# Eight-core graph network kernel: finer signals around the transposed norm tiles, and a new step order

### What does this kernel compute?

```python
h = relu(layernorm(x)); x = x + elu(softmax(mask(leaky(s1 + s2.T))) @ (h @ w))          # layer 0
h = relu(layernorm(x)); x = x + relu(heads_softmax(mask(q @ k.T / sqrt(32))) @ v) @ Wo  # layer 1, 8 heads
h = relu(layernorm(x)); x = x + elu(per-head softmax(mask(leaky(s_i + s_j))) @ (h @ W)) # layer 2, 8 heads
h = relu(layernorm(x)); c = heads_softmax(mask(q @ k.T / sqrt(32))) @ v                 # layer 3, 8 heads
gate = sigmoid([c, h] @ Wg.T + bg); x = x + gate * h + (1 - gate) * c
```

### Which lines change?

VectorE signals each of the four normalised tiles by itself, and the first transposes (`ht:v.0`) wait tile by tile. The products `v0`, `vp`, `qk` and `rows` wait for each half of the transposed rows just ahead of the multiplication that reads it. The table of steps, the choices of MOVERS and EDGES and the DELAY of every engine are new, GpSimd's among them. The work of each step stays as it is. The first lines of both tables and all the rest of the diff:

```diff
 TABLE = """
-ht:0.0 stats:0 norm:0 ht:0.1 w0:0 v0:0.0 v0:0.1 mask:0 v0:0.2 v0:0.3 stats:1 s2:0 ht:1.0 norm:1 e:0.0 ht:1.1 v0:1.0
-v0:1.1 mask:1 v0:1.2 e:0.1 v0:1.3 e:0.2 tr:0.0 tr:0.1 e:0.3 s2:1 pv0:0.0 tr:0.2 e:1.0 pv0:0.1 e:1.1 tr:0.3 elu:0.0
-pv0:0.2 pv0:0.3 tr:1.0 e:1.2 elu:0.1 elu2:0.0 tr:1.1 elu2:0.1 pv0:1.0 stats:2 tr:1.2 pv0:1.1 pv0:1.2 ht:2.0 ht:2.1
-ad:0 maskt:0.0 norm:2 qk:2.0.0 e:1.3 elu:1.0 qk:2.0.1 elu2:1.0 vp:2.0 tr:1.3 pv0:1.3 wa:0 elu:1.1 sc:2.0 elu2:1.1
-vp:2.1 sc:2.1 tr:2.0 stats:3 qk:2.1.0 sc:2.2 sc:2.3 sc:2.4 sc:2.5 tr:2.1 sc:2.6 tr:2.2 qk:2.1.1 tr:2.3 sc:2.7 tr:2.4
...
+stats:0 w0:0 ht:0.0 norm:0 ht:0.1 v0:0.0 v0:0.1 stats:1 mask:0 v0:0.2 v0:0.3 s2:0 e:0.0 norm:1 ht:1.0 ht:1.1 e:0.1
+mask:1 e:0.2 v0:1.0 v0:1.1 v0:1.2 tr:0.0 v0:1.3 e:0.3 s2:1 tr:0.1 pv0:0.0 tr:0.2 e:1.0 e:1.1 pv0:0.1 tr:0.3 pv0:0.2
+elu:0.0 e:1.2 pv0:0.3 elu:0.1 elu2:0.0 tr:1.0 tr:1.1 bias:0 elu2:0.1 maskt:0.0 stats:2 ad:0 pv0:1.0 pv0:1.1 tr:1.2
+pv0:1.2 norm:2 e:1.3 ht:2.0 ht:2.1 elu:1.0 qk:2.0.0 qk:2.0.1 vp:2.0 elu2:1.0 tr:1.3 wa:0 pv0:1.3 elu:1.1 sc:2.0
+maskt:0.1 elu2:1.1 vp:2.1 sc:2.1 stats:3 tr:2.0 qk:2.1.0 sc:2.2 sc:2.3 sc:2.4 sc:2.5 tr:2.1 sc:2.6 qk:2.1.1 tr:2.2
...
 """
...
 MOVERS = {
     0: "aaaa",
-    1: "aadd",
-    2: "aaddaadaadadadddaadaaaddaddaaada",
-    3: "daaaadadaaadddddaadaaaaaaaadaada",
-    6: "adaadddadadaadaadaaaaaaadaaaaada",
-    7: "aaaddaaadadaddaaaadaaaaaadddaada",
+    1: "dadd",
+    2: "aadaadaaadaaddaddaddaadaddaaadda",
+    3: "aaaaaadadaaaddaaaadaaaaaaaaaadaa",
+    6: "aaaaaaaaaaadddaaaaaaaaaaaddadada",
+    7: "aadaaaaadaaaddaaaddadaaadadaaaaa",
 }
 
-EDGES = {4: "daddaada", 5: "ddddaada"}
+EDGES = {4: "adaddada", 5: "adaddada"}
 
 DELAY = {
-    "act": {"sc": 4, "e": 2, "v0": 1, "rb": 1, "pc": 1, "ms": 4, "xa": 4, "vp": 2, "qk": 2, "gate": 1, "pv0": 1,
-            "stats": -1, "z2": 1, "y": -3, "ri": -2, "ad": -2, "ga": -1, "w0": 1, "cn": -2, "wa": -1, "maskt": 2},
-    "dve": {"mask": 5, "xp": 4, "elu2": 1, "bc": 3, "y": 1, "maskt": 4, "qk": 3, "xa": 7, "gate": 5, "cn": 6,
-            "no": 2, "v0": -1, "w0": -2, "pv0": 1, "rb": -1, "ms": -2, "cols": 2, "norm": -1, "wa": -2, "ad": -1,
-            "bias": 2, "z2": -1},
-    "pe": {"pv": 4, "mask": 2, "ad": 1, "ri": -1, "z2": -3, "ht": 1, "wa": -2, "e": 1, "cols": -1, "elu2": -3,
-            "cn": 1, "vp": 1, "no": 1, "w0": 1},
+    "pe": {"ad": 7, "bc": -1, "bias": 10, "cn": 2, "cols": 5, "e": 9, "elu": -1, "elu2": 1, "ga": 3, "gate": 1,
+            "ht": -1, "mask": 5, "maskt": -2, "ms": 2, "no": 6, "norm": 1, "pv": 4, "pv0": -1, "rb": -1, "ri": 10,
+            "rows": 2, "stats": 13, "vp": 1, "w0": -2, "xb": -1, "y": 2, "z2": 8},
+    "act": {"ad": 4, "bias": 4, "cn": -2, "cols": 6, "e": 6, "elu2": 13, "ga": 5, "gate": 8, "ht": -2, "mask": 11,
+            "maskt": 5, "ms": -3, "no": 1, "norm": 10, "pc": 1, "pv": 15, "pv0": -1, "qk": 1, "rb": 1, "ri": 14,
+            "rows": 4, "s2": -3, "sc": 4, "stats": -3, "v0": -2, "vp": 2, "w0": 1, "xa": 5, "xp": 2, "y": -1,
+            "z2": 10},
+    "dve": {"ad": 3, "bc": 2, "bias": 1, "cn": 11, "cols": 13, "e": 3, "elu": 1, "elu2": 1, "ga": 13, "gate": 11,
+            "ht": 6, "mask": 2, "ms": 9, "no": 1, "norm": 1, "pc": 1, "pv": -1, "pv0": -3, "qk": 3, "rb": 13,
+            "ri": 2, "rows": 1, "s2": -3, "stats": 2, "v0": -1, "vp": 12, "w0": 4, "wa": 1, "xa": 6, "xb": 13,
+            "xp": -3, "y": 2, "z2": 2},
+    "pool": {"ad": 8, "bc": -3, "bias": 4, "cn": -2, "cols": 7, "e": 7, "elu2": 11, "ga": 3, "gate": 15, "ht": -1,
+            "mask": 2, "maskt": -2, "ms": 13, "no": -3, "norm": 13, "pc": 5, "pv": 10, "pv0": 2, "qk": 7, "rb": 9,
+            "ri": 1, "rows": -2, "s2": 4, "sc": -2, "stats": 9, "tr": 11, "v0": 10, "vp": 7, "w0": 3, "wa": 13,
+            "xa": 2, "xb": 9, "xp": 13, "y": 4, "z2": 8},
 }
 
 
...
             if by == engine:
                 TOTAL[event] = TOTAL.get(event, 0) + 1
                 COUNT[event, step] = TOTAL[event]
+
+
+def portion(event, step, k, n):
+
+    return n * (COUNT[event, step] - 1) + k + 1
 
 
 def users(*kinds):
...
                 if kind == "norm":
                     dve.wait_ge(S["rstd_ready"], done("rstd_ready", ("stats", v)))
                     for t in range(NT):
-                        ins = vec.tensor_scalar(hn[g][:, t, :], x[g][:, t, :], mv[g][:, t, 0:1], rstd[g][:, t:t + 1],
-                                                op0=ALU.subtract, op1=ALU.mult)
-                    ins.then_inc(S["normed"], 1)
+                        vec.tensor_scalar(hn[g][:, t, :], x[g][:, t, :], mv[g][:, t, 0:1], rstd[g][:, t:t + 1],
+                                          op0=ALU.subtract, op1=ALU.mult).then_inc(S["normed"], 1)
                 if kind == "qk":
                     split_free(dve, step)
                     dve.wait_ge(S["hi_ready"], done("hi_ready", step))
...
                     last.then_inc(S["wa_made"], 1)
                 if kind == "ht":
                     j = step[2]
-                    pe.wait_ge(S["normed"], done("normed", ("norm", v)))
-                    for t in range(NT):
+                    for t in range(NT):
+                        if j == 0:
+
+                            pe.wait_ge(S["normed"], portion("normed", ("norm", v), t, NT))
                         last = nc.tensor.transpose(bank[:, P * t:P * t + P], hn[g][:, t, P * j:P * j + P], ident[:, :])
                     last.then_inc(S["ht_made"], 1)
                     if L > 0 and j == 1:
 
                         pe.wait_ge(w_loaded[L], 16 * W_LOADS[L])
-                if kind in ("v0", "vp", "rows", "qk"):
-                    pe.wait_ge(S["ht_ready"], done("ht_ready", ("ht", v, 1)))
                 if kind == "v0":
                     t = step[2]
                     pe.wait_ge(w0_loaded, 16)
                     pe.wait_ge(S["w0_ready"], done("w0_ready", ("w0", 0)))
                     for c in range(DC):
+                        pe.wait_ge(S["ht_ready"], done("ht_ready", ("ht", v, c)))
                         last = mm(bank[:, 0:D + 2], hts[:, c, P * t:P * t + P], w0_s[:, c, :],
                                   start=c == 0, stop=c == DC - 1)
                     last.then_inc(S["v_made"], 1)
...
                     for k in range(2):
                         t = 2 * step[2] + k
                         for c in range(DC):
+                            if k == 0:
+                                pe.wait_ge(S["ht_ready"], done("ht_ready", ("ht", v, c)))
                             last = mm(bank[:, D * k:D * k + D], hts[:, c, P * t:P * t + P], wv[:, c, :],
                                       start=c == 0, stop=c == DC - 1)
                     last.then_inc(S["v_made"], 1)
...
                     _, _, b, which = step
                     wp = w_s["qk"[which] + str(L)]
                     for c in range(DC):
+                        pe.wait_ge(S["ht_ready"], done("ht_ready", ("ht", v, c)))
                         last = mm(bank[:, :], wp[:, c, P * b:P * b + P], hts[:, c, :], start=c == 0, stop=c == DC - 1)
                     last.then_inc(S["qk_made"], 1)
                 if kind == "rows":
                     pe.wait_ge(S["wa_ready"], done("wa_ready", ("wa", 0)))
                     for c in range(DC):
+                        pe.wait_ge(S["ht_ready"], done("ht_ready", ("ht", v, c)))
                         last = mm(bank[0:40, :], wa[:, c, :], hts[:, c, :], start=c == 0, stop=c == DC - 1)
                     last.then_inc(S["rows_made"], 1)
                 if kind == "cols":
```

More of the change, by code:

```diff
@@ L70 @@
[L70 to L94, removed]
@@ L95 @@
-sc:7.24 tr:7.18 gate:6.1 sc:7.25 sc:7.26 pv:7.1 tr:7.19 tr:7.20 rb:7.0 tr:7.21 no:7.0 tr:7.22 sc:7.27 sc:7.28
-tr:7.23 tr:7.24 sc:7.29 tr:7.25 tr:7.26 sc:7.30 sc:7.31 pv:7.2 cn:7.0 tr:7.27 tr:7.28 ri:7.1 tr:7.29 tr:7.30 pv:7.3
-rb:7.1 tr:7.31 ga:7.0 ga:7.1 no:7.1 cn:7.1 gate:7.0 gate:7.1
+stats:0 w0:0 ht:0.0 norm:0 ht:0.1 v0:0.0 v0:0.1 stats:1 mask:0 v0:0.2 v0:0.3 s2:0 e:0.0 norm:1 ht:1.0 ht:1.1 e:0.1
+mask:1 e:0.2 v0:1.0 v0:1.1 v0:1.2 tr:0.0 v0:1.3 e:0.3 s2:1 tr:0.1 pv0:0.0 tr:0.2 e:1.0 e:1.1 pv0:0.1 tr:0.3 pv0:0.2
@@ new lines @@
+elu:0.0 e:1.2 pv0:0.3 elu:0.1 elu2:0.0 tr:1.0 tr:1.1 bias:0 elu2:0.1 maskt:0.0 stats:2 ad:0 pv0:1.0 pv0:1.1 tr:1.2
+pv0:1.2 norm:2 e:1.3 ht:2.0 ht:2.1 elu:1.0 qk:2.0.0 qk:2.0.1 vp:2.0 elu2:1.0 tr:1.3 wa:0 pv0:1.3 elu:1.1 sc:2.0
+maskt:0.1 elu2:1.1 vp:2.1 sc:2.1 stats:3 tr:2.0 qk:2.1.0 sc:2.2 sc:2.3 sc:2.4 sc:2.5 tr:2.1 sc:2.6 qk:2.1.1 tr:2.2
+sc:2.7 tr:2.3 sc:2.8 tr:2.4 tr:2.5 sc:2.9 tr:2.6 sc:2.10 sc:2.11 tr:2.7 sc:2.12 tr:2.8 pv:2.0 sc:2.13 sc:2.14 tr:2.9
+norm:3 tr:2.10 sc:2.15 tr:2.11 sc:2.16 ht:3.0 tr:2.12 sc:2.17 ht:3.1 ri:2.0 tr:2.13 tr:2.14 sc:2.18 sc:2.19 sc:2.20
@@ new lines @@
+tr:2.15 qk:3.0.0 tr:2.16 sc:2.21 sc:2.22 sc:2.23 tr:2.17 tr:2.18 qk:3.0.1 tr:2.19 sc:2.24 sc:2.25 tr:2.20 sc:2.26
+pv:2.1 tr:2.21 sc:2.27 tr:2.22 sc:2.28 sc:2.29 tr:2.23 tr:2.24 rb:2.0 tr:2.25 sc:2.30 sc:3.0 tr:2.26 tr:2.27 no:2.0
```

(24 more changed lines are left out.)

### Where does the old version spend its time?

The page is one execution under the profiler, slowest core; times in us unless marked ns, Lnnn a source line. Parts: engine busy times, 40 slices in busy tenths (PEclk is TensorE's granted clock), DMA queues, the critical chain, the costliest instruction groups (busy, mean ns, idle before and its releaser), DMA issues. The chain is left out here.

```text
span 335.0 us, 7451 instructions; the slowest of 8 cores (333.3 to 335.0 us)
## 1 busy us (share of the span) xinstructions
PE 296.8 (89%) x2652; PEld 223.2 (67%) x2652; DVE 256.5 (77%) x621; ACT 223.5 (67%) x527; POOL 76.9 (23%) x128
## 2 busy tenths in 40 slices
PE   0789977899999997999877899999977899999993
PEld 0658745666687676789645667579854576687773
DVE  2459884598898898998795498998959748887734
ACT  1147724499897688869685078765875949978821
POOL 2110311250000105537831010634864000000000
PEclk9999999799999999999999999999997999999998
DMA  6990003526350073000000430044000071800101
GB/s 135 287 298 2 2 1 64 125 45 146 66 124 3 1 166 87 0 3 4 4 2 0 108 81 0 3 95 97 2 2 0 0 164 36 182 2 31 34 2 63
DMA packets 14954, 20.68 MB, mean 62 GB/s; under 512 B 2371, under 2 KB 7750, under 8 KB 14918
## 3 DMA queue, kind: packets, MB, share of 16 engines
q1 hardware_dynamic: 14918, 20.20, 25.3%
HBM read 6.56 MB, written 1.05 MB: 23 GB/s over the span
## 5 line engine op out<-in xcount | busy, mean ns | idle before, releaser
L797 DVE CUSTOM_DVE_ANT_0 probs<-pscore,mask 128x512 f32<-128x512 f32 x128 | 84.2, 685 | 21.6 <-issue 18.5
L668 ACT ACTIVATE probs<-probs,shift 128x512 f32<-128x512 f32 x128 | 91.6, 718 | 12.2 <-DVE shift L797 12.0
L1039 PE MATMUL ptrans<-ident,probs 128*128 128x128 f32 x544 | 79.1, 276 | 7.7 <-ACT probs_t L677 4.7
L1039 PEld LDWEIGHTS ptrans<-ident,probs 128*128 128x128 f32 x544 | 62.6, 141 | 27.6 <-issue 11.9
L1032 PE MATMUL pscore<-stack 96*128 96x512 f32 x128 | 57.0, 485 | 5.1 <-DVE shift L797 2.9
L677 ACT ACTIVATE probs_t<-ptrans 128x512 f32<-128x512 f32 x82 | 47.4, 592 | 8.8 <-PE ptrans L1039 8.1
L1065 PE MATMUL pout<-probs_t,val 128*32 128x256 f32 x512 | 32.0, 392 | 1.3 <-ACT val L602 1.3
L402 DVE COPY probs_t<-ptrans 128x512 f32<-128x512 f32 x46 | 31.0, 684 | 2.7 <-PE ptrans L1039 2.6
L1032 PEld LDWEIGHTS pscore<-stack 96*128 96x128 f32 x128 | 22.8, 191 | 12.5 <-DVE shift L797 4.8
L1135 PE MATMUL ptrans<-part,edges 128*128 128x66 bf16 x768 | 25.7, 193 | 0.1
L1135 PEld LDWEIGHTS ptrans<-part,edges 128*128 128x128 bf16 x768 | 24.4, 97 | 1.9 <-issue 1.5
(11 more groups left out here) (136 smaller groups left out, 491.9 us busy)
## 6 DMA issues: line engine op xcount, KB each, us to landing
stack<-split SPq DMA_DIRECT2D x96, 128.0 KB, 2.4
probs_t<-in_adj SPq DMA_DIRECT2D x2, 1024.0 KB, 9.8
x<-in_x SPq DMA_DIRECT2D x8, 128.0 KB, 4.9
result<-hn SPq DMA_DIRECT2D x4, 256.0 KB, 2.2
w_v<-in_wv SPq DMA_DIRECT2D x2, 256.0 KB, 7.6
w_qk<-in_wg SPq DMA_DIRECT2D x1, 512.0 KB, 4.0
ot<-in_w0t SPq DMA_DIRECT2D x1, 256.0 KB, 3.1
w_s<-in_w SPq DMA_DIRECT2D x1, 256.0 KB, 5.6
```

Of the source, the lines that this page charges most:

```text
L668: sc.activation(buf[:, :], buf[:, :], ACT.Exp, scale=-1.0, bias=shift[g][:, step[2]:step[2] + 1], accum_out=sums[g][:, b, t, head:head + 1 ...
L797: vec.tensor_tensor_reduce(out=probs[turn(step, SCORES) % RING][:, :], in0=pscore[turn(step, SCORE_BANKS) % 3][:, :], in1=mask[g][:, t, :] ...
L1039: last = nc.tensor.transpose(dst[:, P * c:P * c + P], src[:, P * c:P * c + P], ident[:, :])
```

### How long did it take before?

| quantity | before |
|---|---|
| median of 3 runs | 337.83 us (337.01 to 339.35) |
| profiled execution: its own time | 336.75 us |
| span of its slowest core (all: 333.3 to 335.0) | 335.0 us |
| mean granted TensorE clock, over cores | 0.986 to 0.991 of full speed |
| TensorE products busy | 296.8 us, 89% |
| VectorE busy | 256.5 us, 77% |
| ScalarE busy | 223.5 us, 67% |
| GpSimd busy | 76.9 us, 23% |
| DMA | 20.68 MB, mean 62 GB/s |

### Did it help?

New time over old: 0.9737, so faster.

The kernel after took 329.36 us (median of 4 runs, 328.3 to 329.99) against 337.87 us before (337.01 to 339.35): a ratio of 0.9737, 95% interval 0.9714 to 0.976, or 8.5 us faster. The profiled execution took 329.58 us; its slowest core spans 327.7 us, where the one before spans 335.0 us.

What follows compares the result with a forecast made beforehand. The prediction took TensorE to bound the kernel where the change acts, idle for the first 9.8 us. It summed 337.8 - 2.4 - 1.2 - 0.2 = 334.0 us, between 329.5 and 338.3 us.

Steps and rivals of the forecast that it cites:

- an earlier start: Kernel start: early tiny products and per-tile signals bring the first real product from 13.8 to about 11.2 us; 2.4 us counted.
- the tile signals behind it: Beyond the start, TensorE waited 2.5 us in four places for normalised tiles; signals per tile may save half, 1.2 us.
- the new order: Layers 1 to 3: evictions move from VectorE to ScalarE, gaps may close or open; no sign given, only 0.2 us counted.
- early products: At the start, eight tiny products for layer 1's extra weight columns, needing only weights, go before the transposes into TensorE's idle time.
- The slower side: Layers 1 to 3: a misplaced step stalls TensorE, adding 6.3 us, to 341.7 us; slower by over 1% had chance 0.11.

### Why was the prediction wrong?

The forecast was 334.0 us in a range of 329.5 to 338.3 us; 329.36 us was measured, 8.5 us faster where 3.8 us had been expected, and just outside the range. The direction was right. The forecast added up three terms: 2.4 us for an earlier start, 1.2 us for the tile signals behind it, and 0.2 us for the new order.

**The main cause.** The 8.5 us have two parts. With the finer signals alone in the old order the kernel took 334.36 us: 3.5 us. The other 5.0 us came when the new sequence of steps (with its delays) and the new split of the evictions between ScalarE and VectorE were added together. Neither does it alone: new sequence with old split 342.7 us, old sequence with new split 351.7 us, both new 329.4 us.

**The step that failed most: the new order was given "no sign and only 0.2 us".** It was worth 5.0 us on top of the signals, and with the old signals still 4.9 us (332.94 against 337.83 us). The forecast reasoned that less work on VectorE might be a small gain. Work as such was not it: with only the split changed, VectorE was busy for 250.4 instead of 256.6 us and the kernel 17 us slower. TensorE then waited 10.0 instead of 3.8 us for evictions by ScalarE on core 3, which is 6 of the 17 us; the rest is spread over smaller waits and longer products. What the new order closed can be read from TensorE's waits: 6.9 us on the slowest core before the change, for VectorE to empty score banks (2.9 and 1.1 us) and move transposed probabilities (1.6 us) and for ScalarE's values (1.3 us). All four are gone after it, and they are still there, 6.0 us on core 3, in the old order with finer signals and early products. Against them stand 1.9 us of new waits for edge maps and 1.0 us more for ScalarE's evictions. What one could have read beforehand is the size of the room, not the sign. TensorE was busy for 33.73 of 40 us from 160 to 200 us, where VectorE and ScalarE were busy for 28 and 23 us; after the change it was busy for 36.32 us there. Which moves of the table close the waits was not isolated, nor the share of the delays or of the edge maps.

**The start: 2.4 us forecast, nothing measured from the early products.** The first real product was forecast at 11.2 us and began at 11.42 us, but partly by luck. The transposes were to begin near 8.5 us. They began at 9.55 us, because the tiny products waited until 7.85 us for their weights to land and held TensorE for 1.84 us. From there the first product came after 1.9 us and not after 2.7 us. In the old order with finer signals, adding the early tiny products left the time at 334.43 us (334.36 without). The forecast named the second graph's rows as a thing that still arrives when it did, and took 0.2 us off for it. That was the error. Before the change TensorE began the second graph's transposes at 20.2 to 21.4 us, after its own backlog, and on every core the rows had been normalised before that, so their arrival mattered little. With the backlog done earlier, their arrival is what TensorE waits for: 4.35 us on the slowest core of the kernel after. And it varies: with the early products in the old order, normalising began at 16.7 us on the earliest core and 19.7 us on the latest, and the cores' spans ran from 327.4 to 332.7 us. The mean core did gain, 1.2 us; the metric takes the slowest.

**The clock took a part too.** While TensorE waits at 17 to 21 us, its granted clock falls. The kernel after, slowest core, in steps of 5 us from 15 us (busy time of PE, PEld, DVE, ACT, POOL, then granted clock, DMA share, GB/s):

```profile
15.00:20.00 5.00, 1.53 (x9) 0.86 (x7) 2.77 (x8) 1.37 (x3) 1.20 (x2) 0.98 0.94 289
20.00:25.00 5.00, 3.55 (x11) 2.54 (x12) 4.02 (x14) 1.20 (x2) 1.07 (x3) 0.50 0.96 296
25.00:30.00 5.00, 4.43 (x20) 3.49 (x19) 4.90 (x11) 2.58 (x7) 2.52 (x4) 0.84 0.17 58
```

Before the change, the same core (core 0):

```profile
15.00:20.00 5.00, 4.45 (x15) 3.33 (x15) 3.36 (x11) 1.55 (x4) 2.05 (x2) 1.00 0.96 292
20.00:25.00 5.00, 3.94 (x21) 2.94 (x22) 3.36 (x12) 3.03 (x7) 0.00 (x0) 1.00 0.94 307
```

TensorE worked for 1.53 us of the five and then ran at half clock, 1.2 instead of 2.4 GHz, for the next five. The Trainium skill, page "TensorE: Matmul & The Clock Gate", section "Part 1: The HAM clock gate", says that the slow clock is the default and that activity releases it. These rows agree: 0.50 after the hole, 0.84 and then 1.00 once TensorE works again. The row for the first 5 us does not, as it reads 1.00 with TensorE idle; yet the eight transposes at 9.55 us took 1.95 us, longer than the 1.65 us below. The price of the fall is read from the same work at either level. In the kernel after, the second graph's eight transposes took 2.21 us on the slowest core and 1.65 us on core 5, which kept its full clock, and the twelve products behind them took 4.35 and 2.85 us:

```profile
23.58 4.35 PE L994 MATMUL pmisc<-w_s,ht 128*128 128x258 f32 x12
```

```profile
21.53 2.85 PE L994 MATMUL pmisc<-w_s,ht 128*128 128x258 f32 x12 [0.34 <-ACT ht L605]
```

With the 0.34 us that core 5 waited taken off, that is 1.7 us in all. Such a fall need not come at the start. Core 5 had one at 59.9 us and spans 327.3 us, nearly as much as the slowest. Why the clock falls near 60 us on one core and not on another stays open.

**The tile signals: right, and the halves left out.** Half of 2.5 us of waits, 1.2 us, was expected behind the start. On core 3 these waits fell from 1.9 to 0.4 us, and with the tile signals alone the kernel was 1.9 us faster, which also holds the 0.6 us by which finer signals alone advance the first product. The wait for only half of the transposed rows had no term behind the start; it brought some 1.2 us more by the ratios, a loose figure. It was overlooked because the trace before listed only 0.7 us of waits for those evictions, all told. In the new order with the old signals they are 3.7 us: a wait that hardly shows in one order can show in another. Whether the signals are worth more there is not settled: 3.6 us by the medians and 4.5 us by the ratios, against 3.5 and 3.0 us in the old order.

**The slower side did not come** (a misplaced step that stalls TensorE, 341.7 us). But losses of that size are real: both mixed kernels show them, at 342.7 and 351.7 us.

### What carries over to other kernels?

Where every engine runs a fixed order, the sequence and the split of work between engines are one choice: test them together, and price a new order by the idle time that it could close, in either direction, not by zero. When work is moved ahead, look at once for the next thing that TensorE will wait for, at how late it lands on the latest core, and at what the hole does to the clock. Compare cores of one execution: where the metric is the slowest core, a gain on the mean core can be lost.

### What did the runs show of the hardware that was not expected?

- Input loads on eight cores at once (between 248 and 360 GB/s from 10 to 15 us on five cores of two executions) land at different times from core to core: the second graph's rows could first be read at 12.3 us on one core and 14.6 us on another in one execution, and the last tile's at 17.6 us on one core of the kernel after.
- After a hole of 4.35 us in TensorE's work early on, its granted clock was 0.50 from 20 to 25 us and 0.84 from 25 to 30 us. Before the change the granted clock from 15 to 30 us was 1.00 on all eight cores; after it, 0.89 on six, 0.77 on one and 1.00 on one. The holes on the six were only 1.3 to 1.9 us long; on the one that kept its clock it was 1.0 us.
- One fall of the granted clock to half near 60 us cost a core some 1.6 us of 330: with finer signals and early products in the old order, the same products took that much longer on two cores with the fall than on one without.
